# Dense attention of a decoder kernel: order of the row fetches, engine of the first weight splits, and place of the four additions of a tile

### What does this kernel compute?

```python
out = residual + (routed + shared)          # routed: 4 weighted expert rows of each token
x = x + attn(layernorm(x), W_Q, W_K, W_V, W_O, b_Q, b_K, b_V, b_O)

q = einsum('bpd,hde->bphe', x, W_Q) + b_Q   # 16 heads of 128; k and v alike
scores = where(causal, einsum('bqhe,bkhe->bhqk', q, k) / sqrt(128), -1e5)
z = einsum('bkhe,bhqk->bqhe', v, softmax(scores))
out = einsum('bqhe,hed->bqd', z, W_O) + b_O
```

### What was edited?

It does five things.

1. Tiles 6 and 7 land in buffers of their own (parts of `d_zh`, `d_zl`, `d_Vh`, `d_Vl`), and POOL fetches tiles 0 to 7 one behind the other, with one reciprocal root of a tile between the second and third row of the tiles from 2 on. Tiles 8 to 15 are fetched at the end of passes 18 to 25.
2. The low parts of the first weight set are computed by VectorE ahead of everything else, and no longer by POOL.
3. The projection of v for pass 0 is done when tiles 0 and 1 are ready, ahead of q and k. VectorE's work for tiles 0 to 7 is put in a new order; POOL's `bias` of tiles 0 to 7 moves behind the scaling in passes 0 and 1.
4. In passes 20 to 27 the four additions stand singly: behind VectorE's part of `p` q, of `p` k, of `t` 1 and of `t` 2; the statistics of this one tile stand behind `p` v. The batches of statistics at passes 28 and 31 go; the two reciprocal roots on POOL stand in passes 27 and 28.
5. In `steps`, the first `x` group of a pass moves from behind `p` q to behind `p` k, and the second, in passes with a predecessor, from behind `p` v to ahead of it.

```diff
-        self.proj = [("q", 0), ("k", 0), ("v", 0)]
+        self.proj = [("v", 0), ("q", 0), ("k", 0)]
@@ steps
-        s += [("x", t) for t in a]
         if prev:
             s.append(("t", 0))
         if ("k", i + 1) in self.index:
             s.append(("p", "k", i + 1))
+        s += [("x", t) for t in a]
...
         if prev:
             s.append(("t", 2))
+            s += [("x", t) for t in b]
         if ("v", i + 1) in self.index:
             s.append(("p", "v", i + 1))
-        s += [("x", t) for t in b]
+        if not prev:
+            s += [("x", t) for t in b]
@@ dense_rows, dense_landed
+    if t == 6:
+        return (M.zh, M.zl)[k // 2][:, k % 2, :].bitcast(F32)
+    if t == 7:
+        return (M.Vh, M.Vl)[k // 2][:, 1, 2 * (k % 2):2 * (k % 2) + 2, :].rearrange("p a n -> p (a n)").bitcast(F32)
...
+    if t in (2, 3, 6, 7):
+        return f"d_own{t}", 64
+    return f"d_g{t % 2}", 64 * (t // 4 + 1 if t < 8 else (t - 8) // 2 + 3)
@@ dense_pe
-        e.wait_ge(S["d_xl"], 4 * O.batch(u) + 4)
+        e.wait_ge(S["d_xl"], 2 if (kind, i) == ("v", 0) else 4 * O.batch(u) + 4)
...
-    for t in range(4):
-        turn_x(t)
+    turn_x(0)
+    turn_x(1)
+    project("v", 0)
+    turn_x(2)
+    turn_x(3)
     project("q", 0)
     project("k", 0)
-    project("v", 0)
@@ dense_act
-    for t in range(4):
+    for t in range(3):
         turn_x(t)
-    for k in "qkv":
-        project(k, 0)
+    project("v", 0)
+    turn_x(3)
+    project("q", 0)
+    project("k", 0)
@@ dense_dve
+    def split_first():
+        for j in range(3):
+            e.wait_ge(S["d_wh"], j + 1)
+            e.tensor_tensor(M.wl[:, j, :, :], W.w[:, j, :, :], M.wh[:, j, :, :].bitcast(F32), ALU.subtract).then_inc(S["d_wl"], 1)
+        e.wait_ge(S["d_woh"], 1)
+        e.tensor_tensor(M.wol[:, :, :], W.wo[:, :, :], M.woh[:, :, :].bitcast(F32), ALU.subtract).then_inc(S["d_wol"], 1)
...
-    def combine(t):
+    def combine(t, rows=range(4)):
...
-    def stats(b):
-        e.wait_ge(S["d_cb"], 4 * b + 4)
-        ln_stats_dve(e, S, dv, G, range(4 * b, 4 * b + 4))
+    def stats(t):
+        e.wait_ge(S["d_cb"], t + 1)
+        ln_stats_dve(e, S, dv, G, range(t, t + 1))
...
-    for t in range(4):
-        combine(t)
-        e.wait_ge(S["d_cb"], t + 1)
-        ln_stats_dve(e, S, dv, G, range(t, t + 1))
-        if t >= 2:
-            turn_x(t - 2)
-        if t:
-            norm(t - 1)
+    split_first()
+    combine(0)
+    stats(0)
+    combine(1)
+    norm(0)
+    stats(1)
+    combine(2)
+    turn_x(0)
+    norm(1)
+    stats(2)
+    turn_x(1)
+    combine(3)
+    norm(2)
+    stats(3)
     turn_x(2)
+    project("v", 0)
     norm(3)
     turn_x(3)
-    for k in "qkv":
-        project(k, 0)
+    combine(4)
+    project("q", 0)
+    combine(5)
+    project("k", 0)
     for i in range(NI + 2):
-        if i in (28, 31):
-            stats(2 if i == 28 else 3)
+        adding = i - 12 if 20 <= i < 28 else -1
...
-                if i == 0:
-                    combine("qkv".index(s[1]) + 4)
-                if i == 0 and s[1] == "v":
+                if adding >= 0:
+                    if s[1] == "v":
+                        stats(adding)
+                    else:
+                        combine(adding, ("qk".index(s[1]),))
+                if i == 0 and s[1] == "q":
+                    stats(5)
+                if i == 0 and s[1] == "k":
                     combine(7)
-                    stats(1)
-                    norm(4)
-                    norm(5)
-                if 20 <= i < 28 and s[1] == "v":
-                    combine(i - 12)
...
                 turn_p(i - 1, s[1])
+                if adding >= 0 and s[1] >= 1:
+                    combine(adding, (s[1] + 1,))
...
+            if i == 0 and s == ("s", 1):
+                stats(4)
+                combine(6)
+            if i == 0 and s == ("s", 3):
+                for t in (6, 7):
+                    stats(t)
+                norm(4)
+                norm(5)
@@ dense_pool
-    for t in range(4):
-        fetch(t)
-        if t >= 2:
-            ln_rstd_pool(e, S, G, range(t - 2, t - 1), t - 1)
-    split_w(0, 0)
...
-    fetch(4)
-    fetch(5)
+    fetch(0)
+    fetch(1)
+    for t in range(2, 6):
+        fetch(t, (0, 1))
+        rstd(t - 2)
+        fetch(t, (2, 3))
+    fetch(6)
+    fetch(7)
     e.wait_ge(G.dense_bias, 64)
-    split_o(0)
-    for t in range(4):
-        bias(t)
-    fetch(6)
-    fetch(7)
-    ln_rstd_pool(e, S, G, range(4, 8), 5)
+    rstd(4)
...
         if i == 0:
-            for t in range(4, 8):
-                bias(t)
-            fetch(8)
-            fetch(9)
+            for t in (5, 6, 7):
+                rstd(t)
...
+        if i < 2:
+            for t in range(4 * i, 4 * i + 4):
+                bias(t)
-        if 20 <= i < 26:
+        if 18 <= i < 26:
             fetch(i - 10)
         if i == 27:
-            ln_rstd_pool(e, S, G, range(8, 12), 6)
-        if i == 30:
-            ln_rstd_pool(e, S, G, range(12, 16), 7)
+            ln_rstd_pool(e, S, G, range(8, 12), 12)
+        if i == 28:
+            ln_rstd_pool(e, S, G, range(12, 16), 16)
```

More of the change, by code:

```diff
@@ L1613, in dense_rows @@
         return M.qk[:, 0, k, :].bitcast(F32)
+    if t == 6:
+        return (M.zh, M.zl)[k // 2][:, k % 2, :].bitcast(F32)
+    if t == 7:
+        return (M.Vh, M.Vl)[k // 2][:, 1, 2 * (k % 2):2 * (k % 2) + 2, :].rearrange("p a n -> p (a n)").bitcast(F32)
     return M.cmb[:, t % 2, k, :]
 def dense_landed(t):
-    return ("d_g2", 64) if t == 2 else ("d_g3", 64) if t == 3 else (f"d_g{t % 2}", 64 if t < 2 else 64 * (t // 2))
+    if t in (2, 3, 6, 7):
+        return f"d_own{t}", 64
+    return f"d_g{t % 2}", 64 * (t // 4 + 1 if t < 8 else (t - 8) // 2 + 3)
 def dense_sp(e, S, a, M, W, G):
@@ L1770, in project @@
             h = 2 * (i // 4 % 8) + i % 2
-            if c == 0:
+            if i == 0:
                 e.wait_ge(G.dense_bias, 64)
@@ L1825, in dense_dve @@
     ps, O, dv = G.ps, DENSE, Own(S["dve"])
-    def combine(t):
-        sem, n = dense_landed(t)
-        e.wait_ge(S[sem], n)
-        for k in range(4):
+    def split_first():
[5 more added lines that the diff above has]
+    def combine(t, rows=range(4)):
+        for k in rows:
             if k:
-                e.wait_ge(dv.sem, n)
+                e.wait_ge(dv.sem, combine.last)
+            else:
+                sem, n = dense_landed(t)
+                e.wait_ge(S[sem], n)
             u = e.scalar_tensor_tensor(out=G.X[:, t, :], in0=dense_rows(M, t, k), scalar=G.Wt[:, t, k:k + 1], in1=G.X[:, t, :], op0=ALU.mult, op1=ALU.add)
             if k < 3:
-                n = dv.inc(u)
-        u.then_inc(S["d_cb"], 1)
-    def stats(b):
-        e.wait_ge(S["d_cb"], 4 * b + 4)
-        ln_stats_dve(e, S, dv, G, range(4 * b, 4 * b + 4))
+                combine.last = dv.inc(u)
+            else:
+                u.then_inc(S["d_cb"], 1)
+    def stats(t):
+        e.wait_ge(S["d_cb"], t + 1)
+        ln_stats_dve(e, S, dv, G, range(t, t + 1))
     def norm(t):
-        e.wait_ge(S["ln_rstd"], t + 1 if t < 4 else t // 4 + 4)
+        e.wait_ge(S["ln_rstd"], t + 1 if t < 8 else t // 4 + 7)
         if t >= 2:
@@ L1928, in dense_dve @@
                         norm(2 * i - 49)
-                if i == 0:
-                    combine("qkv".index(s[1]) + 4)
-                if i == 0 and s[1] == "v":
-                    combine(7)
-                    stats(1)
-                    norm(4)
-                    norm(5)
-                if 20 <= i < 28 and s[1] == "v":
-                    combine(i - 12)
+                if adding >= 0:
+                    if s[1] == "v":
+                        stats(adding)
+                    else:
+                        combine(adding, ("qk".index(s[1]),))
+                if i == 0 and s[1] == "q":
+                    stats(5)
+                if i == 0 and s[1] == "k":
+                    combine(7)
             elif s[0] == "x":
@@ L1957, in dense_pool, with fetch, rstd @@
     O = DENSE
-    def fetch(t):
-        if t >= 4:
-            e.wait_ge(S["d_cb"], t - 3 if t < 6 else t - 1)
-        for k in range(4):
+    def fetch(t, rows=range(4)):
+        if t >= 4 and t not in (6, 7) and rows[0] == 0:
+            e.wait_ge(S["d_cb"], t - 3 if t < 10 else t - 1)
+        for k in rows:
             e.indirect_dma_start(out=dense_rows(M, t, k), out_offset=None, in_=eoscr,
                                  in_offset=bass.IndirectOffsetOnAxis(ap=G.GI[:, t, k:k + 1], axis=0)).then_inc(S[dense_landed(t)[0]], 16)
+    def rstd(t):
+        ln_rstd_pool(e, S, G, range(t, t + 1), t + 1)
     def split_w(ws, j):
@@ L1982, in norm @@
         e.tensor_scalar(P, P, M.rv[:, y, q:q + 1], None, ALU.mult).then_inc(S["d_nm"], 1)
-    for t in range(4):
-        fetch(t)
-        if t >= 2:
-            ln_rstd_pool(e, S, G, range(t - 2, t - 1), t - 1)
-    split_w(0, 0)
-    ln_rstd_pool(e, S, G, range(2, 3), 3)
-    split_w(0, 1)
```

(13 more changed lines are left out.)

### Where does the old version spend its time?

How to read it: one execution, slowest core, us unless ns; L and a number is a source line. 1 busy time by engine, 2 the same in 40 slices (tenths; PEclk the granted TensorE clock), 3 DMA queues, 4 the chain that set the end, 5 groups by cost and what they waited for, 6 DMA issues and landing times.

```text
span 3665.5 us, 47045 instructions
## 1 busy us (share of the span) xinstructions
PE 3204.6 (87%) x17558; PEld 2202.9 (60%) x17591; DVE 1996.4 (54%) x3342; ACT 1514.6 (41%) x2663; POOL 1489.6 (41%) x1366
## 2 busy tenths in 40 slices
PE   7899987999997889999983999988999999348987
PEld 3344433444444468888863788876888888225664
DVE  3444444777775434444436454555444444568886
ACT  2222222666673134444431444333344444355543
POOL 2333322333323556666636343454434433114444
PEclk9998997999997899999996999999999999769998
DMA  3000000000002045566654010121100100210000
GB/s 111 1 1 1 1 1 9 4 1 1 1 1 91 13 151 191 194 199 200 197 155 121 26 46 24 47 75 31 33 24 30 41 24 7 103 46 9 12 12 15
DMA packets 134084, 206.36 MB, mean 56 GB/s; under 512 B 10810, under 2 KB 64911, under 8 KB 132708
## 3 DMA queue, kind: packets, MB, share of 16 engines
q1 hardware_dynamic: 116452, 152.98, 12.7%
q0 software_dynamic: 17408, 50.38, 4.8%
HBM read 161.29 MB, written 42.04 MB: 55 GB/s over the span
## 4 chain that ended last, share of the span: by engine, by line
PE 56%; DVE 17%; ACT 6%; issue 6%; POOL 2%; DMA 1%; another core or an unknown queue 0%; POOLq 0%; ACTq 0%; DVEq 0%; SPq 0%
PE ps L1365 9%; PE ps L1367 9%; PE ps L1366 9%; PE ps L829 4%; PE ps L2172 3%; PE ps L840 3%; PE ps L796 2%; DVE d_PTl L1889 2%; DVE d_mx L1874 2%; PE ps L1085 2%; PE ps L817 2%; PE ps L2193 1%; DVE f_raw L2415 1%; ACT d_PTh L1788 1%; ACT d_qk L1773 1%
## 5 line engine op out<-in xcount | busy, mean ns | idle before, releaser
L1982 POOL TENSOR_SCALAR d_P<-d_P,d_rv 128x128 f32<-128x128 f32 (+3 forms) x256 | 277.3, 1095 | 553.6 <-DVE d_rv L1882 553.5
L932 DVE TENSOR_REDUCE b_mx<-ps 128x2 f32<-128x1024 f32 x256 | 311.3, 1224 | 105.7 <-PE ps L817 104.6
L895 ACT ACTIVATE b_PT<-ps 128x512 f32<-128x512 f32 x512 | 278.3, 596 | 92.8 <-PE ps L829 88.8
L1487 POOL TENSOR_TENSOR x_wl<-x_wr,x_wh 128x1024 fp32r<-128x1024 f32 x96 | 227.5, 2396 | 185.5 <-ACT x_wh L1411 185.5
L1781 ACT ACTIVATE d_P<-ps,d_nb 128x128 f32<-128x128 f32 (+3 forms) x256 | 135.3, 529 | 258.9 <-DVE d_nb L1876 250.1
L829 PE MATMUL ps<-b_Q,b_KT 64*128 64x512 f32 x512 | 230.4, 453 | 10.6 <-ACT b_PT L895 10.6
L1365 PE MATMUL ps<-d_xh,d_wh 128*128 128x512 f32 x512 | 215.6, 421 | 1.6 <-DVE d_xl L1851 1.6
L1889 DVE TENSOR_TENSOR d_PTl<-ps,d_PTh 128x384 fp32r<-128x384 f32 (+1 forms) x192 | 114.7, 598 | 166.5 <-ACT d_PTh L1788 166.5
L1366 PE MATMUL ps<-d_xl,d_wh 128*128 128x512 f32 x512 | 204.0, 398 | 0.0
L1367 PE MATMUL ps<-d_xh,d_wl 128*128 128x512 f32 x512 | 203.5, 398 | 0.0
L1365 PE MATMUL ps<-x_XH,x_wh 128*128 128x512 f32 x512 | 199.3, 389 | 1.4 <-DVE x_XL L1451 1.4
(11 more groups left out here) (357 smaller groups left out, 8776.2 us busy)
## 6 DMA issues: line engine op xcount, KB each, us to landing
x_wr<-in_L_ffn_w SPq DMA_DIRECT2D x32, 1024.0 KB
eoscr<-x_eo SPq DMA_DIRECT2D x32, 1024.0 KB, 5.4
x_wr<-in_L_ffn_w SPq DMA_DIRECT2D x32, 512.0 KB
d_w<-in_L_attn_W_Q SPq DMA_DIRECT2D x32, 256.0 KB
d_w<-in_L_attn_W_K SPq DMA_DIRECT2D x32, 256.0 KB
d_w<-in_L_attn_W_V SPq DMA_DIRECT2D x32, 256.0 KB
d_wo<-in_L_attn_W_O SPq DMA_DIRECT2D x16, 512.0 KB, 3.7
X<-in_x SPq DMA_DIRECT2D x4, 1024.0 KB, 13.7
```

Source lines behind the costliest of these rows:

```text
L895: e.activation(M.PT[:, half, y, h, :], ps[:, 4 + y, :], ACT.Exp, scale=0.25).then_inc(S["b_ex"], 1)
L932: e.tensor_reduce(M.mx[:, r % 2, q, :], ps[:, 2 * (t % 2):2 * (t % 2) + 2, :], AX.X, ALU.max).then_inc(S["b_mx"], 1)
L1487: e.tensor_tensor(M.wl[:, z, k:k + 2, :], W.wr[:, z, k:k + 2, :], M.wh[:, z, k:k + 2, :].bitcast(F32), ALU.subtract).then_inc(S["x_wl"], 1)
L1982: e.tensor_scalar(P, P, M.rv[:, y, q:q + 1], None, ALU.mult).then_inc(S["d_nm"], 1)
```

### What were the times without the change?

| | us |
|---|---|
| median of 3 runs | 3667.53 (3661.3 to 3669.86) |
| the profiled execution's own time | 3666.91 |
| its span | 3665.5 |
| PE busy | 3204.6 (87%) |
| VectorE (DVE) busy | 1996.4 (54%) |
| ScalarE (ACT) busy | 1514.6 (41%) |
| GpSimd (POOL) busy | 1489.6 (41%) |
| mean granted TensorE clock | 0.932 |

### What was predicted before the run?

PE is busy 87% of the span, so only its waits and half-clock time can be won. Terms -27 + 6 - 17.8 = -38.8 against the median of 3667.53 give 3628.5 us, range 3610 to 3645.

### Did it help?

Run time went down by 1.3%.

The changed kernel takes 3615.74 us in the median of 4 runs (3612.37 to 3632.89), the one before 3667.53. The ratio is 0.9871 with a 95% interval of 0.9837 to 0.9905. In a later comparison the same two kernels gave 0.9901, 0.9879 to 0.9923 (medians 3624.45 and 3661.82). The medians differ by 51.8 us in the first comparison and by 37.4 in the later one. The profiled execution took 3617.98 us.

A forecast was written before the change was run, and what follows sets the result against it.

The forecast's parts named there:

- The start, -27: Start of the dense stage, through k of pass 1: 16 us won up to tile 7, 11.2 behind it.
- The price of a low part on VectorE (1.2) and its cover: Start: four first low parts at 1.2 us each, hidden in VectorE's 12.30 us wait for the first rows.
- the lateness of the rows: Start: rows land later because set 1's weights load beside them; 1 us added, bounds nothing and 5.9 us.
- rival B: Start gives half (-16): rows 5.9 us late, half clock 5 us more; 3639.5; sign: first additions after 1934, 1941; chance 0.2.
- The 2.6 of exclusion in `combine(3)`: Start: tile 3's additions lose the 2.6 us excess that a POOL low part had caused by excluding VectorE.
- Passes 20 to 27, +6: Additions of tiles 8 to 15, now standing singly: 6 us slower in sum, bounds -3 and +14.
- 0.45 off each output wait: Passes with output: the chain to `G.X` grows 3.0 us instead of 3.47, winning 0.45 four times, -1.8.
- The collision with POOL's low parts: Passes 22 and 26: the addition behind k waits for a POOL low part, 0.95 us each.
- The half clock that follows the wait stays: Output passes: PE's half clock behind the wait for `G.X` unchanged; twelve output matmuls took 5.42 us at clock 0.52.
- The added half clock behind `z`'s longer waits: Passes 22 and 26: 1.0 us of half clock each behind a wait of some 2.7 us, +2.0.
- Passes 29 to 32, -17.8: Normalization and transposes of tiles 8 to 15: 22.6 us of loss becomes 4.8, bounds -14 and -19.7.
- A, the additions are hidden: Passes 20 to 27: all but 2 of the 24.5 us lost there go; total -67, 3600 us; chance 0.12.

The follow-up runs named there:

- the repeat: The changed kernel and the one before, each run once more without any edit: 3624.45 us and 3658.05 us.
- the version with all edits: Changed kernel with additions and statistics at free places, tile 4's statistics and tile 5's additions before q, pass 0's v last: 3586.78 us.

### Why was the prediction right?

The forecast of 3628.5 with 3610 to 3645 held (3615.74, and 3624.45 in the repeat), and none of the rivals came true. Its terms add up to 3628.7, and the bounds of its terms to 3611.8 and 3647.5. Of the 51.8 us between the medians of the first comparison the changed stretches account for 41.8; that the total lies no farther from the forecast is partly luck of the untouched code. By its steps:

**The start, -27: measured -26.9 and -27.1.** The price of a low part on VectorE (1.2) and its cover held. The term that was mis-sized is the lateness of the rows, for which I allowed 1 us: the first tile came 4.4 late, about 2.6 of it through the weights and most of the rest through POOL's stretched issues, a cost I had put at nothing. The additions of tile 3 began 28.9 us after the first fetch where the forecast had 25.7, and PE began q 1.5 late. That no harm came of it was luck: q took 4.46 us and not 5.53, because the clock came back to full in the middle of it, and VectorE evicted q at 44.1 us, where the forecast had 44.2. Tile 7 was through after 71.5 where the forecast had 72.3. The stretch behind it took 9.37 instead of 8.14: PE had no wait there but a granted clock of 0.72. So 16.9 were won up to tile 7 (forecast 16) and 10.0 behind it (forecast 11.2). Of rival B the first half came true, rows of tile 1 later than its sign; PE's lost 5 us did not. The 2.6 of exclusion in `combine(3)` went as said: 3.10.

**Passes 20 to 27, +6: measured +2.9, and +0.3 in the repeat.** The waits were right. `z`'s wait grew by 1.32 us in passes 20 and 24, 2.09 in 22 and 26 (forecast 1.34 and 2.3), the output's wait is 3.15 to 3.26 (3.2). All long waits together grew by 2.2 us where my terms made 4.0. The larger part of that gap: I took 0.45 off each output wait, but before it stood at 4.19, not 3.62, in two of the four passes, so 1.0 more was won. The collision with POOL's low parts cost 0.77 instead of 0.95:

```profile
2353.85 1.99 DVE L1853 SCALAR_TENSOR_TENSOR X<-d_cmb,Wt,X 128x512 f32<-128x512 f32 x1
2352.88 5.24 POOL L2010 TENSOR_TENSOR d_wl<-d_w,d_wh 128x1024 fp32r<-128x1024 f32 x2
```

The addition behind k waits here for POOL's first low part and takes 1.99 instead of 0.74. The step that failed is "The half clock that follows the wait stays": it became shorter. The twelve output matmuls behind the wait took 4.62, 4.60, 4.37 and 3.02 us, before 5.42, 4.56, 4.42 and 4.59, and 5.46, 5.14, 5.49 and 5.32 in the repeat of before. The first and the last of the four after:

```profile
2338.95:2343.57 4.62, 4.62 (x13) 3.66 (x14) 1.24 (x2) 0.00 (x0) 3.55 (x5) 0.63 0.34 98
2464.11:2467.13 3.02, 3.02 (x13) 2.52 (x14) 1.24 (x2) 0.00 (x0) 1.58 (x2) 1.00 0.00 0
```

That is 2.4 or 4.8 us less than before. The added half clock behind `z`'s longer waits, put at 1.0 each in passes 22 and 26, came as 2.8 in pass 26 and nothing in 22 (last section): the total was near by luck. The time lost beyond the waits adds up in the same way: 27.4 - 19.6 = 7.8 us after (197.59 less five pairs, less the waits), 7.1 in the first trace before and 9.7 in the second. The whole term of the clock lies between +0.7 and -1.9, not at +2.0, and which of the two depends on the trace of before.

**Passes 29 to 32, -17.8: measured -17.8 and -15.1 in the repeat.** The order of transposes carries 11.9 us of it, by experiment. The output's wait for the second tile is 0.73 and 0.78 where I left 0.95. The two traces of before differ by 2.7 here with the same waits for `norm`, at a clock of 0.95 and 0.97. The exact hit in the first comparison is luck to that extent.

**Ahead of the stage, 0: measured -7.4.** No step spoke of it; it is scatter of untouched code. Between the profiled executions, 3666.91 - 38.8 = 3628.1 was forecast and 3617.98 came: 7.4 of these 10.1 us are the scatter and 3.0 the terms.

**A, the additions are hidden:** false at the places chosen, and for the reason given, the exponent's wait for the maximum. Moved off this chain the additions are hidden, and 25 us come.

### What carries over to other kernels?

Idle time of an engine ahead of a wait is no room if the instruction that it waits for depends on what stands behind the inserted work: follow the chain through the other engines first, then look for a place that no chain to the bound engine crosses. Three such places here (behind q, behind the second maximum, behind the output additions) took all the work for 2.3 us in eight passes. Spreading work alone is not enough: at the places first chosen it won 5.7 us and the statistics beside it took them back. Compare two traces stretch by stretch between marks of the same work; the whole time of one execution carries the scatter of every stage that the change did not touch.

### What did the runs show of the hardware?

**POOL's indirect issues beside VectorE's subtractions.** They took 1.98 and 1.97 us instead of 0.95 while VectorE read two SBUF tiles of 128x1024, in all ten profiles with these subtractions on VectorE (1.96 to 1.99), and 0.95 in the three that have them on POOL. The Trainium skill, page "SBUF — State Buffer", section "Who interferes with whom", infers that such a subtraction takes only the read side of the shared ports while writing descriptors needs the write side. By that inference alone the issues would be undisturbed; the rows say otherwise. But an indirect issue also reads its row numbers `GI` from SBUF, so the exclusion between two readers that the prediction draws on may be the cause. Which port is disputed no run here shows. The load of the weights is not the cause: held back, it left the issues at 1.98 and 1.97. And an issue that had begun 0.05 us before the first subtraction (1912.58 against 1912.63) took its 0.95.

**The same wait, another clock.** Two windows of the kernel after over the same work of PE, directly behind the wait of 2.44 us of pass 22 and that of pass 26:

```profile
2361.46:2366.00 4.54, 4.54 (x27) 3.91 (x28) 3.76 (x12) 2.50 (x6) 3.76 (x3) 1.00 0.00 0
2442.63:2449.97 7.34, 7.34 (x27) 6.22 (x27) 3.85 (x12) 2.49 (x6) 5.15 (x3) 0.58 0.03 7
```

Behind the first PE stayed at 2.4 GHz (1.00); behind the second it ran most of the time at 1.2 GHz (0.58 on the mean) and took 2.8 us longer. In the 9.46 us up to the end of the wait PE was busy 6.81 us in both. The repeat of the kernel after did the same in both passes (4.54 and 7.34). Here neither the length of a wait nor the busy time just ahead of it told the clock behind it.

**Untouched stages scatter.** Two executions of which all code up to 1500 us is the same:

```profile
0.00:1500.00 1500.00, 1322.08 (x7477) 690.15 (x7478) 820.35 (x1126) 616.12 (x1021) 562.08 (x692) 0.93 0.13 41
```
```profile
0.00:1500.00 1500.00, 1326.67 (x7420) 692.51 (x7421) 814.14 (x1122) 611.33 (x1014) 554.43 (x688) 0.92 0.12 40
```

The first is the kernel after in its repeat, the second the version with all edits, whose first dense fetch came 14.4 us later. Its granted clock is 0.92 instead of 0.93; PE was busy 4.6 us longer, and 57 matmuls fewer are recorded. Some matmul records can be missing (the two traces of before have 17558 and 17591 for the same program), but VectorE, ScalarE and POOL had done less by then too. That the clock is the whole cause was not tested.
